# Times-V for two steps of the attention loop in every odd step, with a third buffer of exps

## The chip, the cores and the metric

The kernel runs on the 8 cores of one Trainium2 chip, each core on its own eighth of the query rows. The metric is the device time in microseconds (us) of the slowest core, as the median of several runs.

## The reference

One transformer layer over x of shape 1 x 2048 x 128, all in float32: x = x + attention(layernorm(x)), then x = x + ffn(layernorm(x)). Attention has 16 heads of 8 columns:

```
scores = q k^T / sqrt(8) + gate[i] * sum_r relation_probs[i, j, r] * logical_bias[h, r]
out    = softmax(scores) v;  out @ Wo.T + bo
```

The relation probabilities are a softmax over three classes for every pair (i, j), the gate is a sigmoid for each query and head. The feed-forward part is a router (128 to 64, layernorm, gelu, 8 experts, the best two kept and weighed) and 8 experts with a gated gelu (128 to 2 x 512 to 128).

## The kernel before

Each core has 256 own queries (two tiles of 128) and computes keys, values and relation probabilities against all 2048 tokens. A first part (to about 67 us) normalizes and transposes the tokens (xn, then xT), makes keys (kst), values (V), the relation probabilities and the first maxima. The attention loop follows (about 67 to 185 us), then the experts.

**The loop.** The queries are cut into 4 units of 64 (with two heads side by side that is 128 columns), the tokens into 16 tiles of 128: 64 steps k = 16 n + j, unit n, token tile j. Scores are held transposed: tokens on the partitions, and 1024 columns (16 heads x 64 queries) in two of the PSUM banks of psS; steps alternate between its two halves (k % 2). TensorE makes them in parts: `own_biases(k)` (line 1268, matmuls of line 1247, 8 of 48 rows x 64 columns), `products(k)` (line 1287, 8 of 64 rows x 128 columns, float16), and one step later `other_biases(k)` (again 8 of line 1247), whose last one tells ScalarE that the scores are there. All of these use one half of the array's rows each. ScalarE then takes the exp of 128 x 1024 scores into ET (`exps(k)`, line 670), and TensorE multiplies by the values (`times_v(k)`, line 1332): 8 float32 products with all 128 rows and 17 columns of the array, each recorded as two matmuls, 16 in all, into four column groups of psO (accumulated over the 16 steps of a unit).

**The order on TensorE** is written out by hand (lines 1473 to 1502). Step k is: other biases of step k-1, own biases and products of step k, then times-V of step k-2. In steps 2 to 44, which have them, two maxima of scores of a later unit (line 1197, 64 rows x 512 columns, into psM) are woven in by `scores_beside_maxima(k, n, p)`; VectorE reduces each (line 866). The unit's shift made from them goes through `shift_transpose` (j = 13). `outputs`, `out_transpose` and `out_project` of the unit before are at j = 2, 4 and 6, all even steps; the router's transposes and products for the first tile stand at k = 50, 52, 58 and 59, behind long chains of small VectorE instructions (lines 135 to 139 and 953 to 977).

**The waits.** `own_biases(k)` waits until exps(k-2) is done (line 1266), since it writes the same half of psS. `exps(k)` waits for the scores of k, and for times-V of k-2 (line 669), since it writes the same half of ET. `times_v(k)` waits for exps(k). ET is the tile xn, no longer needed as tokens: 2 x 1024 columns of float32. The transposed tokens xT (2048 columns) are last read by the values and the relation logits, ahead of the loop; its second half later takes raw expert weights. ScalarE's own order is exps(k), then what else belongs to step k: the second query tile's logarithms and exps of 128 x 1024 after steps 2, 4, 6, 8, 10, 12, 14 and 17 (lines 603 and 609), `copy_outputs` at j = 0 and `copy_transposed` at j = 3.

Of the kernel before, what the change touches and what calls it, by code (L numbers as in the profile page):

```python
# [18 lines left out]
ACT = mybir.ActivationFunctionType  # L19
AX_X = mybir.AxisListType.X  # L20

P = 128
# [6 lines left out]
NS = 512  # L29
# [52 lines left out]
def build(nc, x, consts, w1, w2, out):  # L82
# [5 lines left out]
    with ctx:  # L88
        def sb(name, shape, dt, c=ctx):
            return c.enter_context(nc.sbuf_tensor(name, shape, dt))  # L90

        def sem(name, c=ctx):
            return c.enter_context(nc.semaphore(name))

        psS = ctx.enter_context(nc.psum_tensor("psS", [P, 2, 2 * NS], F32))
        psO = ctx.enter_context(nc.psum_tensor("psO", [P, NS], F32))
        psM = ctx.enter_context(nc.psum_tensor("psM", [P, 2, NS], F32))
        psX = ctx.enter_context(nc.psum_tensor("psX", [P, NS], F32))
        banks = [psS[:, 0, 0:NS], psS[:, 0, NS:], psS[:, 1, 0:NS], psS[:, 1, NS:],
                 psO[:, :], psM[:, 0, :], psM[:, 1, :], psX[:, :]]  # L100

        cst = sb("cst", [P, N_CONST], F32)

        def C(name):
            return cst[:, AT[name]]

        xs = sb("xs", [P, T, D], F32)
        stats = sb("stats", [P, T, 6], F32)
        mv = sb("mv", [P, T, 2], F32)
        rstd = sb("rstd", [P, T], F32)  # L110
        var = sb("var", [P, T], F32)
        newton = sb("newton", [P, T], F32)

        layer(nc, sb, sem, locals())
# [74 lines left out]
def layer(nc, sb, sem, g):  # L189
    C, xs, banks, cst = g["C"], g["xs"], g["banks"], g["cst"]  # L190
    psS, psO, psM, psX = g["psS"], g["psO"], g["psM"], g["psX"]
    stats, mv, rstd = g["stats"], g["mv"], g["rstd"]
    p_dram, a_dram, w1, w2, out = g["p_dram"], g["a_dram"], g["w1"], g["w2"], g["out"]
    with ExitStack() as ctx:
        xn = sb("xn", [P, T, D], F32, ctx)
        ET = xn[:, :, :].rearrange("p (b t) d -> p b (t d)", b=2)
        xT = sb("xT", [P, S], F32, ctx)
        kst = sb("kst", [P, GROUPS, S], F16, ctx)
        V = sb("V", [P, T, H // VH, VW], F32, ctx)
        wqs = sb("wqs", [P, GROUPS, P], F32, ctx)  # L200
# [74 lines left out]
        s = {name: sem("a_" + name, ctx) for name in names}  # L275
# [44 lines left out]
        def hidden(n):  # L320

            rest, ft = divmod(n, FT)
            t, e = divmod(rest, E)
            return t, e, ft, rest
# [9 lines left out]
        with nc.Block() as block:  # L334
# [231 lines left out]
            def _(act):  # L566
# [98 lines left out]

                def exps(k):
                    act.wait_ge(s["scores"], k + 1)
                    if k >= 2:
                        act.wait_ge(s["av"], k - 1)
                    nc.scalar.activation(ET[:, k % 2, :], psS[:, k % 2, :], ACT.Exp).then_inc(s["exps"], 1)  # L670

                def copy_outputs(n):
                    act.wait_ge(s["av"], T * (n + 1))
# [54 lines left out]
                for k in range(STEPS):  # L728
                    n, j = divmod(k, T)
# [407 lines left out]
            def _(pe):  # L1137
# [78 lines left out]
                def two_maxima(n, p):  # L1216

                    one_maximum(n, p, 1)
                    one_maximum(n, p, 0)
# [6 lines left out]
                def shift_transpose(n):  # L1226

                    if n > 1:
                        pe.wait_ge(s["aT"], n - 1)
                        pe.wait_ge(s["y"], n // 2 - (n % 2 == 0))  # L1230
                    pe.wait_ge(s["sh"], GH * (n + 1))
                    for gr in range(GROUPS):
                        ins = nc.tensor.transpose(psX[:, gr * P:(gr + 1) * P], shpad[:, gr, :], C("ident"))
                    ins.then_inc(s["sh_ps"], 1)
# [33 lines left out]
                def own_biases(k):  # L1268

                    bias_waits(k)  # L1270
                    for block in range(UB):
                        for v in range(SIDES):
                            bias(k, block, v, True)

                def other_biases(k):

                    pe.wait_ge(s["own"], SIDES * (k + 1))
                    for block in range(UB):
                        for v in range(SIDES):
                            ins = bias(k, block, v, False)  # L1280
                    ins.then_inc(s["scores"], 1)
# [17 lines left out]
                def products(k):  # L1299

                    shift_ready(k)
                    for gr in range(GROUPS):
                        for v in range(SIDES):
                            product(k, gr, v)

                def scores_beside_maxima(k, n, p):

                    other_biases(k - 1)
                    one_maximum(n, p, 1)
                    bias_waits(k)  # L1310
                    for block in range(UB):
                        bias(k, block, 0, True)
                    shift_ready(k)
                    for gr in range(2):
                        product(k, gr, 0)
                    for block in range(UB):
                        bias(k, block, 1, True)
                        if block % 2 == 0:
                            product(k, 2 + block // 2, 0)
                    one_maximum(n, p, 0)  # L1320
                    for gr in range(GROUPS):
                        product(k, gr, 1)

                def times_v(k):
                    n, j = divmod(k, T)
                    pe.wait_ge(s["exps"], k + 1)
                    if j == 0 and n > 0:
                        pe.wait_ge(s["osb"], n)
                    for a in range(VP // VG):
                        for r in range(VG):  # L1330
                            at = a * VG + r
                            ins = nc.tensor.matmul(psO[32 * r:32 * r + VW, a * P:(a + 1) * P], V[:, j, at, :],  # L1332
                                                   ET[:, k % 2, at * P:(at + 1) * P], start=j == 0 and a == 0,
                                                   stop=j == T - 1, skip_group_check=True)
                    ins.then_inc(s["av"], 1)

                def outputs(n):
                    pe.wait_ge(s["osb"], n + 1)
                    if n >= 2 and n % 2 == 0:
                        pe.wait_ge(s["y"], n // 2)  # L1340
                    for a in range(VP // VG):
                        ins = nc.tensor.transpose(psX[:, a * P:(a + 1) * P], osb[:, a * P:(a + 1) * P], C("ident"))
                    ins.then_inc(s["o_ps"], 1)

                def out_transpose(n):
                    pe.wait_ge(s["attb"], n + 1)
                    nc.tensor.transpose(psX[0:VP * HD, 2 * P:3 * P], att[:, :, :].rearrange("p h d -> p (h d)"),
                                        C("ident")).then_inc(s["aT_ps"], 1)

                def out_project(t):  # L1350
                    pe.wait_ge(s["aT"], 2 * (t + 1))
                    wo = C("woT").rearrange("p (z d) -> p z d", z=GH)
                    for z in range(GH):
                        ins = nc.tensor.matmul(psX[:, 3 * P:], attT[:, z, :], wo[0:VP * HD, z, :], start=z == 0, stop=z == GH - 1)
                    ins.then_inc(s["y_ps"], 1)
# [117 lines left out]
                for k in range(STEPS):  # L1473
                    n, j = divmod(k, T)

                    pairs = PAIRS_AT[k]
                    if k > 1 and pairs:
                        scores_beside_maxima(k, *pairs[0])
                        pairs = pairs[1:]
                    else:  # L1480
                        if k > 1:
                            other_biases(k - 1)
                            own_biases(k)
                        products(k)
                        if k == 0:
                            other_biases(0)
                    for of, p in pairs:
                        two_maxima(of, p)
                    if k == 2:
                        pe.wait_ge(s["zero_o"], 1)  # L1490
                    if k > 1:
                        times_v(k - 2)
                    if n > 0 and j == OUTPUTS_AT:
                        outputs(n - 1)
                    if n > 0 and j == OUT_TRANSPOSE_AT:
                        out_transpose(n - 1)
                    if n > 0 and n % 2 == 0 and j == PROJECT_AT:
                        out_project(n // 2 - 1)
                    if n + 1 < UNITS and j == SHIFT_AT:
                        shift_transpose(n + 1)  # L1500
                    if k in beside:
                        beside[k](0)
# [12 lines left out]
                for n in range(2, HIDDEN):  # L1515
                    t, e, ft, to = hidden(n)
# [130 lines left out]
```

## Time and profile before

| what | value |
|---|---|
| median of 3 runs | 233.05 us (232.86 to 233.12) |
| the profiled execution's own time | 231.77 us |
| its span, slowest core (core 7) | 230.0 us |
| spans of the eight cores | 224.0 to 230.0 us |
| mean granted clock of TensorE, core 7 | 0.933 |
| TensorE matmul busy | 195.3 us, 85% |
| VectorE busy | 172.2 us, 75% |
| ScalarE busy | 144.0 us, 63% |

Names in the rows: PE is TensorE's matmul, PEld its weight load (which runs beside matmuls), DVE VectorE, ACT ScalarE, POOL GpSimd. L1332 is line 1332. A granted clock of 1.00 is 2.4 GHz, 0.50 is 1.2 GHz. Matmuls are pipelined: a row's duration reaches to the end of the last one's latency, so that rows of one engine overlap, and the starts are the better measure. ET is printed under the name of its tile, xn.

### The profile page before, as it was taken

The page shows a single profiled execution, that of the slowest core. Times are in us where ns is not written, and L with a number is a line of the kernel's source. Part 1 is how long each engine was busy: PE and PEld are TensorE (multiplying, and loading weights), DVE is VectorE, ACT ScalarE, POOL GpSimd, SP SyncE. Part 2 cuts the span into 40 slices and gives each one's busy share as a digit, 9 for nine tenths or more (in the row PEclk, how much of TensorE's full clock was granted, in tenths as well). Part 3 has the DMA queues.
Part 4 walks back from the last instruction along what each step waited for, and adds up shares of the span by engine and source line. Part 5 has one row for each costly group of instructions (what it writes and reads, how often), then busy time and mean ns, then how long its engine had stood idle before and what let it go on. Part 6 is the DMA issues. An engine that isn't in the chain of part 4 may idle for free.

```text
span 230.0 us, 7959 instructions; the slowest of 8 cores (224.0 to 230.0 us)
## 1 busy us (share of the span) xinstructions
PE 195.3 (85%) x3382; PEld 135.2 (59%) x3382; DVE 172.2 (75%) x423; ACT 144.0 (63%) x229; POOL 99.6 (43%) x101
## 2 busy tenths in 40 slices
PE   0079968799968999798999999977958999999995
PEld 0048424334234666565777777644736679999994
DVE  0597848867959679999999989794784357778663
ACT  2025893997781589786776667764634765655552
POOL 8920146193759946998200003692947003210000
PEclk9999997789996599999999999996795899999999
DMA  5800199019326642592464533324239300000000
GB/s 127 230 5 1 38 125 131 5 23 237 118 79 141 178 123 73 167 237 62 140 148 134 139 90 101 99 92 93 59 79 292 85 3 0 3 0 17 3 0 11
DMA packets 13395, 21.19 MB, mean 92 GB/s; under 512 B 3376, under 2 KB 5680, under 8 KB 12848
## 3 DMA queue, kind: packets, MB, share of 16 engines
q1 hardware_dynamic: 13216, 20.22, 35.3%
q10 hardware_dynamic: 144, 0.47, 1.0%
q8 instruction: 26, 0.43, 0.8%
q14 instruction: 9, 0.07, 0.1%
HBM read 14.72 MB, written 4.39 MB: 83 GB/s over the span
## 4 chain that ended last, share of the span: by engine, by line
PE 60%; DVE 27%; issue 4%; ACT 3%; DVEq 0%
PE psO L1332 12%; PE psS L1247 8%; PE psM L1414 6%; PE psS L1287 6%; DVE mx L866 6%; PE psM L1197 6%; PE psS L1401 5%; DVE mx L857 4%; PE psS L1181 4%; DVE newton L135 3%; DVE rstd L139 2%; DVE newton L137 2%; PE psM L1150 1%; PE psS L1168 1%; PE psO L1401 1%
## 5 line engine op out<-in xcount | busy, mean ns | idle before, releaser
L670 ACT ACTIVATE xn<-psS 128x1024 f32<-128x1024 f32 x64 | 65.2, 1024 | 32.8 <-PE psS L1247 32.5
L866 DVE TENSOR_REDUCE mx<-psM 128x1 f32<-128x512 f32 x96 | 61.6, 686 | 9.2 <-PE psM L1197 7.2
L1197 PE MATMUL psM<-kst,qb 64*128 64x512 f16 x128 | 48.9, 407 | 8.4 <-DVE mx L866 3.2
L1332 PE MATMUL psO<-xn,V 128*17 128x128 f32 x1024 | 44.2, 294 | 0.2
L1287 PE MATMUL psS<-qb,kst 64*128 64x128 f16 x512 | 38.6, 229 | 0.0
L1247 PE MATMUL psS<-acur,pst 48*128 48x64 f16 x768 | 31.8, 198 | 0.1
L1332 PEld LDWEIGHTS psO<-xn,V 128*17 128x17 f32 x1024 | 23.7, 101 | 9.5 <-issue 3.3
L1247 PEld LDWEIGHTS psS<-acur,pst 48*128 48x128 f16 x768 | 22.0, 99 | 11.7 <-issue 10.5
L1287 PEld LDWEIGHTS psS<-qb,kst 64*128 64x128 f16 x512 | 26.5, 101 | 0.1
L1197 PEld LDWEIGHTS psM<-kst,qb 64*128 64x128 f16 x128 | 11.8, 96 | 23.5 <-DVE mx L857 11.5
L857 DVE TENSOR_REDUCE mx<-psM 128x1 f32<-128x512 f32 x32 | 20.4, 685 | 6.2 <-PE psM L1197 5.9
L718 ACT ACTIVATE G<-psS,b1s 128x128 f32<-128x128 f32 x43 | 15.5, 368 | 10.2 <-DVE hid L1050 5.1
L1414 PE MATMUL psM<-pst,hid 128*128 128x128 f32 x128 | 21.1, 289 | 0.7 <-DVE xs L1063 0.3
L496 POOL TENSOR_TENSOR pp<-prob,pp 128x2048 f16<-128x2048 f32 (+1 forms) x5 | 16.5, 3299 | 9.6 <-ACT pp L619 9.3
L1401 PE MATMUL psS<-xp,prob 128*128 128x128 f16 x258 | 19.9, 219 | 0.0
L486 POOL TENSOR_TENSOR prob<-prob,ex 128x1024 f32<-128x1024 f32 x6 | 14.6, 2428 | 11.1 <-ACT ex L597 11.1
L1050 DVE SCALAR_TENSOR_TENSOR hid<-psS,b1s,G 128x128 f32<-128x128 f32 x43 | 14.6, 348 | 6.2 <-ACT G L718 5.4
L545 POOL TENSOR_SCALAR xs<-xs 128x1024 f32<-128x1024 f32 x4 | 4.2, 1050 | 31.0 <-DMA xs<-w 31.0
L1414 PEld LDWEIGHTS psM<-pst,hid 128*128 128x128 f32 x128 | 16.7, 191 | 1.4 <-issue 1.0
L1401 PEld LDWEIGHTS psS<-xp,prob 128*128 128x128 f16 x258 | 16.7, 98 | 0.6 <-issue 0.2
L1181 PE MATMUL psS<-xT,dJb 128*128 128x512 f32 x24 | 13.9, 690 | 0.0
L1145 PE MATMUL psX<-cst,xn 128*128 128x128 f32 x8 | 1.9, 356 | 12.3 <-DVE xn L768 12.3
(205 smaller groups left out, 321.9 us busy)
## 6 DMA issues: line engine op xcount, KB each, us to landing
p_parts<-pp SPq DMA_DIRECT2D x8, 512.0 KB, 5.5
pst<-p_parts SPq DMA_DIRECT2D x12, 256.0 KB, 3.4
xs<-w SPq DMA_DIRECT2D x8, 256.0 KB, 2.8
xT<-w SPq DMA_DIRECT2D x8, 256.0 KB, 4.2
kst<-pst SPq DMA_DIRECT2D x12, 128.0 KB, 4.3
pst<-p_parts SPq DMA_DIRECT2D x12, 128.0 KB, 3.0
xs<-x SPq DMA_DIRECT2D x4, 256.0 KB, 8.3
ex<-p_parts SPq DMA_DIRECT2D x4, 256.0 KB, 3.9
```

The costliest lines, as they stand in the source:

```text
L496: nc.gpsimd.tensor_tensor(a[:, first:end, 1, :], prob[:, t, c, first:end, :], a[:, first:end, 0, :], ALU.subtract).then_inc(s["lo"], classes)
L670: nc.scalar.activation(ET[:, k % 2, :], psS[:, k % 2, :], ACT.Exp).then_inc(s["exps"], 1)
L718: nc.scalar.activation(G[:, n % PACE, :], banks[X2_BANKS[n % PACE]][:, 0:P], ACT.Gelu_apprx_tanh, bias=b1s[:, e, FT + ft:FT + ft + 1], sca ...
L857: nc.vector.reduce_max(mx[:, m:m + 1], psM[:, m % 2, :], AX_X).then_inc(s["mxused"], 1)
L866: nc.vector.reduce_max(mx[:, m:m + 1], psM[:, v, :], AX_X).then_inc(s["mxused"], 1)
L1181: nc.tensor.matmul(banks[row % 4], dJb[:, r, :], xT[:, cols(c)], start=True, stop=True).then_inc(s["b_ps"], 1)
L1197: nc.tensor.matmul(out, qb[side, n, gr].rearrange("p z i -> p (z i)"), kst[side, gr, cols(c)], start=True, stop=True).then_inc(s["mxs"], 1)
L1247: return nc.tensor.matmul(score_bank(k, v).rearrange("p (h i) -> p h i", h=HPS)[:, :, at:at + IB], stacks[t, c][side, b, jj * P:(jj + 1) * P],
L1287: ins = nc.tensor.matmul(score_bank(k, v)[:, gr * P:(gr + 1) * P], kst[side, gr, j * P:(j + 1) * P], qb[side, n, gr].rearrange("p z i -> p ...
L1332: ins = nc.tensor.matmul(psO[32 * r:32 * r + VW, a * P:(a + 1) * P], V[:, j, at, :], ET[:, k % 2, at * P:(at + 1) * P], start=j == 0 and a ...
L1401: ins = nc.tensor.matmul(banks[bank][:, 0:P], w1p[:, e, wpart, here], xp[:, xpart, t, :], start=k == 0, stop=k == 2)
L1414: ins = nc.tensor.matmul(banks[SUM_BANK][:, 0:P], hid[:, to % 2, ft, :], w2s[:, e, ft, :], start=ft == 0, stop=ft == FT - 1)
```

## The change

ET becomes three buffers: the two halves of xn and, as the third, the first half of xT. exps(k) writes buffer k % 3 and waits only for times-V of k-3. TensorE does no times-V in even steps; in every odd step from 3 on it does two, of k-3 and of k-2. The wait for the zeroed psO moves to step 3. What follows the loop is as it was.

```diff
--- before.py
+++ after.py
@@ -193,8 +193,9 @@
     p_dram, a_dram, w1, w2, out = g["p_dram"], g["a_dram"], g["w1"], g["w2"], g["out"]
     with ExitStack() as ctx:
         xn = sb("xn", [P, T, D], F32, ctx)
-        ET = xn[:, :, :].rearrange("p (b t) d -> p b (t d)", b=2)
         xT = sb("xT", [P, S], F32, ctx)
+        halves = xn[:, :, :].rearrange("p (b t) d -> p b (t d)", b=2)
+        ET = (halves[:, 0, :], halves[:, 1, :], xT[:, 0:2 * NS])
         kst = sb("kst", [P, GROUPS, S], F16, ctx)
         V = sb("V", [P, T, H // VH, VW], F32, ctx)
         wqs = sb("wqs", [P, GROUPS, P], F32, ctx)
@@ -665,9 +666,9 @@
 
                 def exps(k):
                     act.wait_ge(s["scores"], k + 1)
-                    if k >= 2:
-                        act.wait_ge(s["av"], k - 1)
-                    nc.scalar.activation(ET[:, k % 2, :], psS[:, k % 2, :], ACT.Exp).then_inc(s["exps"], 1)
+                    if k >= 3:
+                        act.wait_ge(s["av"], k - 2)
+                    nc.scalar.activation(ET[k % 3], psS[:, k % 2, :], ACT.Exp).then_inc(s["exps"], 1)
 
                 def copy_outputs(n):
                     act.wait_ge(s["av"], T * (n + 1))
@@ -1330,7 +1331,7 @@
                         for r in range(VG):
                             at = a * VG + r
                             ins = nc.tensor.matmul(psO[32 * r:32 * r + VW, a * P:(a + 1) * P], V[:, j, at, :],
-                                                   ET[:, k % 2, at * P:(at + 1) * P], start=j == 0 and a == 0,
+                                                   ET[k % 3][:, at * P:(at + 1) * P], start=j == 0 and a == 0,
                                                    stop=j == T - 1, skip_group_check=True)
                     ins.then_inc(s["av"], 1)
 
@@ -1486,9 +1487,10 @@
                             other_biases(0)
                     for of, p in pairs:
                         two_maxima(of, p)
-                    if k == 2:
+                    if k == 3:
                         pe.wait_ge(s["zero_o"], 1)
-                    if k > 1:
+                    if k > 2 and k % 2 == 1:
+                        times_v(k - 3)
                         times_v(k - 2)
                     if n > 0 and j == OUTPUTS_AT:
                         outputs(n - 1)
```

## Rows read from the trace of the kernel before

**Rows 1.** The page, part 1: busy time, share of the span and instructions

```profile
PE 195.3 (85%) x3382; PEld 135.2 (59%) x3382; DVE 172.2 (75%) x423; ACT 144.0 (63%) x229; POOL 99.6 (43%) x101
```

**Rows 2.** Costliest groups (busy us, mean ns; idle before), and one row of the waits (total, times, longest)

```profile
L670 ACT ACTIVATE xn<-psS 128x1024 f32<-128x1024 f32 x64 | 65.2, 1024 | 32.8 <-PE psS L1247 32.5
...
PEld psS L1247 <- issue: 14.2, 60, 0.5
```

**Rows 3.** Timeline, 110 to 114 us: start us, us, engine, line, tiles, count

```profile
110.19 0.17 PEld L1247 LDWEIGHTS psS<-acur,pst 48*128 48x128 f16 x8 [0.21 <-issue]
...
110.53 1.02 ACT L670 ACTIVATE xn<-psS 128x1024 f32<-128x1024 f32 x1 [0.32 <-PE psS L1247]
...
110.74 0.22 PEld L1287 LDWEIGHTS psS<-qb,kst 64*128 64x128 f16 x4
...
111.07 0.63 PE L1332 MATMUL psO<-xn,V 128*17 128x128 f32 x16
...
111.63 0.17 PEld L1247 LDWEIGHTS psS<-acur,pst 48*128 48x128 f16 x8 [0.21 <-issue]
...
111.73 0.18 PEld L1247 LDWEIGHTS psS<-acur,pst 48*128 48x128 f16 x5
...
111.96 1.02 ACT L670 ACTIVATE xn<-psS 128x1024 f32<-128x1024 f32 x1 [0.41 <-PE psS L1247]
...
112.41 0.35 PEld L1332 LDWEIGHTS psO<-xn,V 128*17 128x17 f32 x16
...
112.97 0.17 PEld L1247 LDWEIGHTS psS<-acur,pst 48*128 48x128 f16 x8 [0.21 <-issue]
```

**Rows 4.** Timeline of steps 47 and 48, which have no maxima

```profile
149.13 1.94 ACT L670 ACTIVATE xn<-psS 128x1024 f32<-128x1024 f32 x2
...
150.27 0.20 PEld L1247 LDWEIGHTS psS<-acur,ex 48*128 48x128 f16 x8 [0.54 <-issue]
...
150.74 0.35 PEld L1332 LDWEIGHTS psO<-xn,V 128*17 128x17 f32 x16
```

**Rows 5.** Groups by line, 109 to 119 us, VectorE (busy us, mean ns, idle before)

```profile
L866 DVE TENSOR_REDUCE mx<-psM 128x1 f32<-128x512 f32 x14 | 9.0, 686 | 1.1 <-PE psM L1197 0.5
```

**Rows 6.** Line 1332, matmuls: duration ns min/median/max, first and last start us, forms

```profile
L1332 PE MATMUL psO<-xn,V x1024: 270/273/421, 75.3 to 184.4; 128*17 128x128 f32 x171
```

**Rows 7.** Timeline of ScalarE, exps of steps 40 and 42

```profile
140.17 1.02 ACT L670 ACTIVATE xn<-psS 128x1024 f32<-128x1024 f32 x1 [0.59 <-PE psS L1247]
...
142.95 1.02 ACT L670 ACTIVATE xn<-psS 128x1024 f32<-128x1024 f32 x1 [0.41 <-PE psS L1247]
```

**Rows 8.** Timeline of ScalarE, steps 5 to 11

```profile
83.39 1.96 ACT L670 ACTIVATE xn<-psS 128x1024 f32<-128x1024 f32 x2
...
92.03 1.01 ACT L670 ACTIVATE xn<-psS 128x1024 f32<-128x1024 f32 x1
```

**Rows 9.** Timeline of ScalarE at the router's two waits

```profile
157.71 1.02 ACT L670 ACTIVATE xn<-psS 128x1024 f32<-128x1024 f32 x1 [3.84 <-PE psS L1247]
...
171.88 0.26 ACT L696 ACTIVATE hu<-hu 128x64 f32<-128x64 f32 x1 [3.28 <-DVE hu L967]
```

**Rows 10.** Timeline at the half clock, two steps

```profile
77.72 1.05 PE L1332 MATMUL psO<-xn,V 128*17 128x128 f32 x16
...
78.70 0.24 PEld L1247 LDWEIGHTS psS<-acur,pst 48*128 48x128 f16 x8 [0.41 <-issue]
...
79.14 1.02 ACT L670 ACTIVATE xn<-psS 128x1024 f32<-128x1024 f32 x1 [0.41 <-PE psS L1247]
...
80.10 1.05 PE L1332 MATMUL psO<-xn,V 128*17 128x128 f32 x16
```

**Rows 11.** Windows: stretch, length, busy of PE, PEld, DVE, ACT, POOL, granted clock, DMA

```profile
95.00:105.00 10.00, 8.81 (x239) 6.48 (x240) 9.37 (x16) 7.85 (x10) 9.02 (x7) 1.00 0.74 188
...
147.00:157.00 10.00, 6.85 (x205) 4.58 (x203) 9.24 (x16) 5.77 (x7) 8.39 (x6) 0.97 0.24 80
...
156.50:163.30 6.80, 6.43 (x120) 4.43 (x124) 2.62 (x13) 3.77 (x6) 2.22 (x3) 0.50 0.47 112
```

## The prediction, made before the changed kernel was run

> **What bounds the kernel now.** I read the busy shares first, then the costliest groups and the waits, then the timeline of a few steps, and the windows last. TensorE is the busiest engine with 85% [rows 1]; that alone does not say that it sets the pace. The groups show ScalarE idle for 32.5 us in front of its 64 exps, always for the last score matmul, and the weight loads that open a step idle 14.2 us in 60 places with nothing to wait for [rows 2]. That last is the cost that the change goes after: it stands wherever the array turns from times-V (128 rows, 17 columns) to the biases (48 rows, 128 columns).
>
> The timeline shows one step closely [rows 3]. Steps begin (the x8 loads of line 1247) at 110.19, 111.63 and 112.97: lengths 1.44 and 1.34 us, 2.78 for two. Within the step that begins at 111.63 the own biases load from 111.73 on (0.10 after the start), the exp of the scores that were finished at the step's head starts at 111.96 (0.33 after) and lasts 1.02, times-V begins at 112.41 (0.68 after the own biases) and ends the step 0.56 later. Now the wait that matters: the own biases at 111.73 need the exps two steps back, which ran from 110.53 to 111.55. They came 0.18 us after that end. How much of this is slack is shown where the wait does bind [rows 4]: the first of two exps that start at 149.13 ends at 150.15, and the biases load at 150.27, after 0.54 idle. So 0.12 us is the way of the signal, and the slack in that step is 0.06 us. The path exps to own biases to times-V to other biases to exps is nearly closed already, although no view names it as the bound. VectorE is close too: 14 reductions in 10 us, 9.0 busy [rows 5].
>
> **What the change does, part by part.**
>
> *Fewer turns of the array.* In the step from 110.19 the last products load until 110.96 and times-V starts at 111.07 (0.11), and from times-V to the next biases it is 0.56 us [rows 3]. The 16 matmuls of one times-V take 0.63 [rows 3], the last of them its own 0.27 [rows 6]; so the starts cover 0.36 us. They come in four rounds over the four column groups, so three intervals make 0.36 and a round is 0.12. A second times-V right behind the first adds four rounds, 0.48 us. A merged pair therefore costs 0.56 + 0.48 and saves 0.11 + 0.56 - 0.48 = 0.19 us of TensorE's time. There are 31 pairs (odd steps 3 to 63): 5.9 us at most. The upper bound for one is the whole of both gaps, 0.21 + 0.11 = 0.32, the lower one 0.
>
> The Trainium skill names this cost ("TensorEngine Tiling (Array Packing)", Key Properties: changing the tiling mode drains TensorE); the trace agrees with the 0.21 us of idle loads at every such turn. By that rule alone the sum would be a gain.
>
> *The even step gets short.* Without times-V and its turn it is 1.34 - 0.56 - 0.11 = 0.67 us. But the exp whose scores were finished at its head starts 0.33 after the head, whatever is left out behind, and ends at 0.33 + 1.02 = 1.35; with the signal, 1.47. The next step's own biases want to start at 0.67 + 0.10 = 0.77. They wait 0.70 us, and behind them in TensorE's order stand the products, both times-V and the other biases that ScalarE waits for. The third buffer does not help: it frees exps from times-V, while this wait is for psS, which still has two halves. From the head of the even step: 1.47 to the own biases, 0.68 to times-V, 0.48 + 0.56 = 1.04 for the two, together 3.19 us against 2.78 now. So a clean pair of steps loses 0.41 us: 0.70 of wait less the 0.19 saved and the slack and unevenness of the two lengths. VectorE has four reductions in it, 9.0 / 14 = 0.64 each and 2.6 together, and does not add to this.
>
> *Where this counts.* The 31 pairs go by their odd step:
> - 21 to 27 and 41, 43: clean, 2.78 now (140.17 to 142.95 [rows 7] has the same length): 6 x 0.41 = +2.5.
> - 5 to 11: ScalarE has a third piece of 128 x 1024 in every pair and is the bound. From the exps of step 5 at 83.39 to those of step 11 at 92.03 is 8.64, 2.88 per pair [rows 8]. The new path of 3.19 is longer: 4 x 0.31 = +1.2. The three activations, 2.88 together, fit beside it.
> - 13 to 19 and 29 to 39, ten pairs: one of the two steps is lengthened by VectorE's shift, by outputs or by the transposes of j = 2, 4 and 6. These waits cover the new one in part. On the other side outputs and its followers stand in even steps, so their turn of the array stays. Bounds -0.19 (all covered) and +0.41 (nothing covered); I take +0.05 each, nearer to the lower one, as VectorE's chains are not changed: +0.5.
> - 45 to 57, seven pairs: they run up to the router's transposes, where ScalarE idles 3.84 us until TensorE has its tokens and 3.28 us for line 967 [rows 9]. VectorE's chain sets that end; what these pairs lose, at most 7 x 0.41 = 2.9 us, lies in those 7.1 us: 0. Were that cover gone, it would be 2.9 more.
> - 3, 59 and 61, at the half clock: times-V takes 78.70 - 77.72 = 0.98 [rows 10], the turn ahead about 0.20, the second times-V some 0.9. Removed 1.18, added 0.9. The exp starts 0.44 after the head and with the signal ends at 1.58; the own biases want to start at about 2.38 - 1.18 + 0.20 = 1.40 (2.38 is the step, from times-V at 77.72 to the next at 80.10). Wait 0.18, net -0.10: 3 x -0.1 = -0.3.
> - 63, at full clock and without maxima: 0.33 + 1.02 + 0.12 + (150.74 - 150.27 = 0.47 [rows 4]) + 1.04 = 2.98. The same path with one times-V is 2.50, the least that two such steps take now; between 0 and +0.48 I take +0.2.
>
> *The rest.* The three waits of exps on times-V never bind, before or after, as times-V comes before the other biases that they wait for: 0. The xT buffer is last read ahead of the loop and the raw weights use its other half: 0; if its place mattered, one exp in three would show another length than 1.02. copy_outputs at j = 0 waits for the last times-V of a unit, which stays in step j = 1: 0. No DMA is added or moved; SP and POOL wait on scores alone, which come later by the amounts above, and the weights they bring are used after 185 us.
>
> **Sum.** 2.5 + 1.2 + 0.5 + 0 - 0.3 + 0.2 = +4.1; I say +4.0. Against the profiled execution (231.77 us, span 230.0) that is 235.8. The median of the runs lies 1.28 above that execution, so the forecast is 233.05 + 4.0 = 237.0.
>
> **Rivals.**
> 1. *The turns decide, and the time falls.* This needs the wait for exps not to bind: either ScalarE's 1.02 us is covered by something in the even step, or the slack is larger than I read. It decides from a stall under 0.19 per pair. Price: -31 x 0.19 = -5.9, so 227.2 us. For it speak the 60 idle places [rows 2] and a TensorE at 85%. Against it: only 0.67 us of work is left where 1.47 must pass.
> 2. *No difference.* VectorE's maxima and chains take up more than I gave them: all ten mixed pairs give -0.19 (-1.9 in place of +0.5), and half of the ten clean and ScalarE-bound pairs' 3.7 is given back in front of the shifts. 4.0 - 2.4 - 1.9 = -0.3, within what counts as the same: 233.0 us. Against it: a reduction waits for its own max product, which stands in TensorE's order ahead of the delayed biases, and is late with them.
> 3. *Slower still, by the clock.* TensorE will idle some 0.7 in 3.2 us, so it is at work for 78% of a pair. A stretch with 88% kept the full level, one with 69% (0.97 granted) was followed by 6.8 us at half [rows 11]; 78% lies between. One such stretch inside the clean steps costs: pairs of 2 x 2.38 - 0.1 = 4.66 in place of 3.19, so 6.8 x (1 - 3.19 / 4.66) = 2.1 us; one makes 239.1, two 241.2. The Trainium skill says the same in its own way ("TensorE: Matmul & The Clock Gate", A second HAM failure mode: psum-queue depth-cycling): short idles between groups of matmuls, again and again, can bring the clock down. No row of the loop's steady part shows it, so its chance is small.
>
> That the change doesn't do what it says can be left out: the order of TensorE is written by hand, and the buffers are free.
>
> **How the numbers follow.** The forecast has 0.73, the clock 0.12, no difference 0.05, the gain 0.10. A measurement of this kernel can tell about 0.2%, 0.47 us, from no change. So slower 0.85, same 0.05, faster 0.10. The range: downward, the mixed pairs at -0.19 give 237.0 - 2.4 = 234.6, and a signal of 0 in place of 0.12 takes 1.2 more (ten pairs), 233.4; to take in the second rival it starts at 232.6. Upward, the mixed pairs at +0.41 give 240.6, and one stretch at the half clock 239.1; I end it at 241.0. Left out are the gain (0.10) and some 0.07 above.
>
> **What would show it.** In the timeline of the changed kernel at a steady place: even steps of about 0.7 us; own biases of odd steps 0.12 behind the end of an exp, with an idle time of 0.5 us or more on the weight loads in front of them; exps in twos, one right behind the other (0.92 apart, as the two of 1.94 in [rows 4]), then a gap to the next two, 3.2 us from pair to pair; the turns' idle places in line 1247 at about half their number. The waits should name ScalarE for PE L1247 some 15 to 25 times. I am wrong if pairs of steps take under 2.78 us there, if exps stay evenly spaced, or if the granted clock in 85 to 145 us is under 1.00.

## The result and the profile after

The changed kernel takes 235.3 us (median of 8 runs, 233.4 to 236.2) against 232.96 for the kernel before (8 runs): the ratio is 1.0096, with a 95% interval of 1.0051 to 1.0141, so 1.2 to 3.3 us slower. (In some executions of any kernel the chip is in a slower state; the ratios in this text leave those out, and of the profiles only that of run 1 is one.) Forecast were 237.0 and slower; the direction and the range held, the loss is somewhat over half of the 4.0 us forecast.

The timeline of the changed kernel at a steady place (core 5, two steps; L1248, L1198, L1333 and L867 are what lines 1247, 1197, 1332 and 866 were) answers to [rows 3]:

```profile
109.19 0.17 PEld L1248 LDWEIGHTS psS<-acur,pst 48*128 48x128 f16 x8 [0.21 <-issue]
...
109.53 1.99 ACT L671 ACTIVATE xn<-psS 128x1024 f32<-128x1024 f32 x2 [0.94 <-PE psS L1248]
...
109.74 2.48 DVE L867 TENSOR_REDUCE mx<-psM 128x1 f32<-128x512 f32 x4 [0.68 <-PE psM L1198]
110.16 0.17 PEld L1248 LDWEIGHTS psS<-acur,pst 48*128 48x128 f16 x8 [0.29 <-PE psS L1288]
...
110.48 0.09 PEld L1198 LDWEIGHTS psM<-kst,qb 64*128 64x128 f16 x1 [0.15 <-DVE mx L867]
...
110.61 0.17 PEld L1248 LDWEIGHTS psS<-acur,pst 48*128 48x128 f16 x5
...
111.08 0.09 PEld L1198 LDWEIGHTS psM<-kst,qb 64*128 64x128 f16 x1
...
111.41 0.35 PEld L1333 LDWEIGHTS psO<-xT,V 128*17 128x17 f32 x16
...
112.41 0.17 PEld L1248 LDWEIGHTS psS<-acur,pst 48*128 48x128 f16 x8 [0.21 <-issue]
```

An even step begins at 109.19, the odd one at 110.16, the next even one at 112.41: 0.97 + 2.25 = 3.22 us, where two steps took 2.78. The exps come in twos, as forecast. Both times-V take 112.41 - 111.41 = 1.00, so the second costs 0.44. Three things in these lines are to be seen. The even step does not last 0.67 us but 0.97, and its idle 0.29 has a name: the weight load of the other biases waits for the end of the products just before it. The own biases of the odd step load at 110.61, 0.06 after the first exp's end (109.53 + 1.02), but with no idle time of their own in front of them: the max product just ahead had waited 0.15 for VectorE. And VectorE, nearly always at work before [rows 5], works 2.48 us and is idle 0.68, in every pair:

```profile
112.95 2.48 DVE L867 TENSOR_REDUCE mx<-psM 128x1 f32<-128x512 f32 x4 [0.73 <-PE psM L1198]
116.17 2.48 DVE L867 TENSOR_REDUCE mx<-psM 128x1 f32<-128x512 f32 x4 [0.73 <-PE psM L1198]
```

The waits of the weight loads, total, times and longest, answer to the last of [rows 2]. In the kernel before:

```profile
PEld psM L1197 <- DVE mx L866: 6.9, 16, 1.1
...
PEld psS L1247 <- ACT xn L670: 0.5, 2, 0.3
...
PEld psS L1247 <- PE psS L1287: 0.3, 1, 0.3
```

In the changed one:

```profile
PEld psS L1248 <- issue: 7.9, 35, 0.4
PEld psM L1198 <- DVE mx L867: 7.4, 19, 1.0
PEld psS L1248 <- PE psS L1288: 7.0, 25, 0.4
...
PEld psS L1248 <- ACT xn L671: 1.7, 4, 0.5
...
PEld psS L1248 <- ACT xT L671: 1.4, 3, 0.5
```

The places with nothing to wait for went from 60 to 35. What came in their stead is above all the wait for TensorE's own products, from 1 place to 25. The wait of the biases for ScalarE is named in 7 places in place of 2, and not in the 15 to 25 of the forecast; that of the max products for VectorE in 19 in place of 16.

The window from 85 to 145 us shows TensorE's clock at the full level throughout (the row's last but two):

```profile
85.00:145.00 60.00, 54.83 (x1473) 41.25 (x1468) 49.13 (x89) 42.06 (x47) 24.10 (x15) 1.00 0.48 130
```

Where the time went, by the starts of exps in each core's timeline of ScalarE (mean of 16 cores: two profiled executions of either kernel; both ends of a stretch have the same parity, or the changed kernel is one times-V behind):

| stretch | before | after | difference | forecast |
|---|---|---|---|---|
| to exps 0 | 66.7 | 67.0 | +0.3 | 0 |
| exps 0 to 4 (half clock) | 13.1 | 12.3 | -0.7 | -0.1 |
| exps 4 to 44 | 64.5 | 68.1 | +3.6 | +4.2 |
| exps 44 to 63 | 35.7 | 34.9 | -0.8 | 0 |
| after exps 63 | 47.0 | 47.1 | +0.1 | 0 |
| span | 227.0 | 229.4 | +2.4 | +4.0 |

### The profile page after: what moved, and what is told of

It reads as the page before. It is cut to its first block, busy times and chain, and to the rows that moved or that the text cites. A ratio compares the mean times of both kernels' runs of the same rounds, so it can differ in the third digit from the quotient of the medians.

```text
span 232.9 us, 7958 instructions; the slowest of 8 cores (227.5 to 232.9 us)
## 1 busy us (share of the span) xinstructions
PE 194.9 (84%) x3382; PEld 138.4 (59%) x3382; DVE 167.3 (72%) x423; ACT 143.3 (62%) x229; POOL 99.6 (43%) x101
## 4 chain that ended last, share of the span: by engine, by line
PE 61%; DVE 23%; ACT 6%; issue 5%; DVEq 0%
PE psO L1333 13%; PE psS L1248 8%; PE psM L1198 8%; PE psS L1288 7%; DVE mx L867 7%; PE psM L1415 6%; PE psS L1402 5%; PE psS L1182 4%; DVE mx L858 4%; DVE newton L137 1%; PE psO L1402 1%; ACT xn L671 1%; PE psO L1190 1%; PE psM L1402 1%; DVE prob L847 1%
## 5 line engine op out<-in xcount | busy, mean ns | idle before, releaser
L867 DVE TENSOR_REDUCE mx<-psM 128x1 f32<-128x512 f32 x96 | 60.6, 684 | 14.6 <-PE psM L1198 14.3
L671 ACT ACTIVATE xn<-psS 128x1024 f32<-128x1024 f32 x43 | 43.6, 1024 | 23.5 <-PE psS L1248 23.4
L1198 PE MATMUL psM<-kst,qb 64*128 64x512 f16 x128 | 49.4, 413 | 8.6 <-DVE mx L867 4.3
L1288 PE MATMUL psS<-qb,kst 64*128 64x128 f16 x512 | 39.4, 225 | 2.8 <-issue 2.8
L1248 PE MATMUL psS<-acur,pst 48*128 48x64 f16 x768 | 32.2, 194 | 3.9 <-ACT xn L671 1.3
L671 ACT ACTIVATE xT<-psS 128x1024 f32<-128x1024 f32 x21 | 21.5, 1024 | 16.9 <-PE psS L1248 16.6
L1248 PEld LDWEIGHTS psS<-acur,pst 48*128 48x128 f16 x768 | 21.4, 96 | 14.6 <-PE psS L1288 5.9
L1288 PEld LDWEIGHTS psS<-qb,kst 64*128 64x128 f16 x512 | 26.0, 98 | 3.2 <-issue 3.2
L1198 PEld LDWEIGHTS psM<-kst,qb 64*128 64x128 f16 x128 | 11.8, 94 | 26.6 <-DVE mx L858 10.5
L1333 PE MATMUL psO<-xn,V 128*17 128x128 f32 x688 | 27.3, 293 | 0.1
L858 DVE TENSOR_REDUCE mx<-psM 128x1 f32<-128x512 f32 x32 | 20.5, 686 | 7.2 <-PE psM L1198 7.0
L1333 PEld LDWEIGHTS psO<-xn,V 128*17 128x17 f32 x688 | 18.1, 103 | 3.6 <-issue 0.6
L487 POOL TENSOR_TENSOR prob<-prob,ex 128x1024 f32<-128x1024 f32 x6 | 14.5, 2425 | 11.5 <-ACT ex L598 11.5
L546 POOL TENSOR_SCALAR xs<-xs 128x1024 f32<-128x1024 f32 x4 | 4.2, 1050 | 35.7 <-DMA xs<-w 35.7
L1182 PE MATMUL psS<-xT,dJb 128*128 128x512 f32 x24 | 14.6, 713 | 0.2 <-DVE qud L813 0.2
```

Source lines behind the costliest of these rows:

```text
L671: nc.scalar.activation(ET[k % 3], psS[:, k % 2, :], ACT.Exp).then_inc(s["exps"], 1)
L858: nc.vector.reduce_max(mx[:, m:m + 1], psM[:, m % 2, :], AX_X).then_inc(s["mxused"], 1)
L867: nc.vector.reduce_max(mx[:, m:m + 1], psM[:, v, :], AX_X).then_inc(s["mxused"], 1)
L1182: nc.tensor.matmul(banks[row % 4], dJb[:, r, :], xT[:, cols(c)], start=True, stop=True).then_inc(s["b_ps"], 1)
L1198: nc.tensor.matmul(out, qb[side, n, gr].rearrange("p z i -> p (z i)"), kst[side, gr, cols(c)], start=True, stop=True).then_inc(s["mxs"], 1)
L1248: return nc.tensor.matmul(score_bank(k, v).rearrange("p (h i) -> p h i", h=HPS)[:, :, at:at + IB], stacks[t, c][side, b, jj * P:(jj + 1) * P],
```

## Experiments

Theory, as the prediction had it: the own biases of odd steps wait for exps, since the even step is short. Rivals: the third buffer's place costs something; merging costs in another way. Each table entry of "pair" below is the time from one exps to the second next at a steady place (steps 21 to 27), "no maxima" that of steps 53 to 55; both are medians of 8 cores. The kernel before has 2.78 and 2.42, the changed one 3.22 and 2.86.

**1. The third buffer alone.** The changed kernel with one times-V in every step:

```diff
-                    if k > 2 and k % 2 == 1:
-                        times_v(k - 3)
-                        times_v(k - 2)
+                    if k > 1:
+                        times_v(k - 2)
```

> The third buffer alone, with one times-V in every step as in the kernel before. My theory (the wait of the own biases for exps, and not the buffer, costs the time): no difference from the kernel before, within 0.5 us, and pairs of steps of 2.78 us at a steady place. Rival (the place of the third buffer or the longer address pattern costs something): half or more of the 2.3 us, so at least +1.2 us.

Ratio to the kernel before 0.9999 (0.9964 to 1.0034), pair 2.78, no maxima 2.42. The steady steps are not touched by the buffer, and no cost of it shows in the whole time; the loss is in the grouping. (The wait for the zeroed psO is back in step 2 as well.)

**2. Both times-V ahead of the own biases.**

```diff
                     other_biases(k - 1)
                     one_maximum(n, p, 1)
+                    two_times_v(k)
                     bias_waits(k)
...
-                    if k > 2 and k % 2 == 1:
-                        times_v(k - 3)
-                        times_v(k - 2)
```

The same call stands ahead of `own_biases(k)` in the steps without maxima.

> The two times-V of an odd step stand ahead of its own biases instead of behind its products, so that they fill the time in which TensorE waited for ScalarE. My theory: the wait of 0.70 us shrinks to under 0.1, pairs of steps go from 3.22 us to between 2.6 and 2.8 (path: 1.47 us from the head of the even step to the second times-V, 0.56 for it, then own biases and products 0.6), and the time falls by about 4 us against the changed kernel, to 0.98 to 0.995 of the kernel before. Rival (merging itself costs, by the clock or by uneven exps): pairs stay above 3.0 us and the time above that of the kernel before.

A clear miss: 1.0285 (1.0241 to 1.0330), pair 3.46, slower than the change itself. ScalarE's wait was gone from in front of the own biases except for a turn of the array, and the pair grew. The timeline of VectorE says where:

```profile
109.36 2.53 DVE L867 TENSOR_REDUCE mx<-psM 128x1 f32<-128x512 f32 x4
112.85 2.51 DVE L867 TENSOR_REDUCE mx<-psM 128x1 f32<-128x512 f32 x4 [0.97 <-PE psM L1198]
116.31 2.51 DVE L867 TENSOR_REDUCE mx<-psM 128x1 f32<-128x512 f32 x4 [0.95 <-PE psM L1198]
```

Its idle time rose from 0.7 to 0.96 us. A pair of steps has four max products for its four reductions, but psM has two banks; the next products cannot be made early, and a block of 1.0 us of times-V leaves VectorE with nothing to reduce. This is read from the timeline; the order was not run with short reductions. It also puts the products of the odd step right ahead of the other biases, and so makes a second bare place of the wait seen above, here with 0.43 idle:

```profile
112.93 0.17 PEld L1248 LDWEIGHTS psS<-acur,pst 48*128 48x128 f16 x8 [0.43 <-PE psS L1288]
```

In the steps without maxima the same order gives 2.58, better than the change's 2.86 though not than 2.42.

**3 and 4. Short exps, in either kernel.** This leaves out the exp of half of the scores:

```diff
-nc.scalar.activation(ET[:, k % 2, :], psS[:, k % 2, :], ACT.Exp)
+nc.scalar.activation(ET[:, k % 2, 0:NS], psS[:, k % 2, 0:NS], ACT.Exp)
```

and the same in the changed kernel.

> The kernel before, with exps on 512 of the 1024 columns (0.51 us in place of 1.02; the other columns of ET keep old values, so half of the weights are left out). This is the base for the next run. Both theories: little change in the steady steps, as TensorE and VectorE with 2.6 us for two steps stand right behind; pairs of steps 2.6 to 2.78.

> The changed kernel with exps on 512 of the 1024 columns. My theory: the path from the head of the even step to the own biases is 0.33 + 0.51 + 0.12 = 0.96 us, the wait falls from 0.70 to about 0.2, and a pair takes 0.96 + 0.68 + 1.04 = 2.68; against the same cut of the kernel before it is the same or faster, by 0 to 3 us. Rival (the loss comes from something else than the wait for exps): pairs stay near 3.2 us and it is slower than the run before it by the same 2 us or more.

An exp now takes 0.60 us. On the kernel before: 0.9952 (0.9915 to 0.9990), pair 2.78, no maxima 2.25. On the changed kernel: 1.0050 (1.0016 to 1.0083), pair 3.22 still, no maxima 2.43 in place of 2.86. So with maxima the wait for exps alone does not set the pair, against my theory; without maxima it does. The timeline of the changed kernel with short exps shows the max products waiting:

```profile
110.11 0.17 PEld L1248 LDWEIGHTS psS<-acur,pst 48*128 48x128 f16 x8 [0.29 <-PE psS L1288]
...
110.43 0.09 PEld L1198 LDWEIGHTS psM<-kst,qb 64*128 64x128 f16 x1 [0.15 <-DVE mx L867]
...
111.03 0.09 PEld L1198 LDWEIGHTS psM<-kst,qb 64*128 64x128 f16 x1 [0.21 <-DVE mx L867]
...
111.36 0.35 PEld L1333 LDWEIGHTS psO<-xT,V 128*17 128x17 f32 x16
```

**5 to 8. Short reductions, and both.** To separate the two paths I shortened the loop's reductions, alone and with the exps (the shift is then made from half of the tokens):

```diff
-nc.vector.reduce_max(mx[:, m:m + 1], psM[:, v, :], AX_X)
+nc.vector.reduce_max(mx[:, m:m + 1], psM[:, v, 0:NS // 2], AX_X)
```

> The kernel before, with the loop's reductions of maxima over 256 of the 512 columns (some 0.42 us in place of 0.69; the shift then comes from half of the tokens). Base for the next run. All theories: pairs of steps at a steady place 2.69 to 2.78 us, set by TensorE's own work, time within 2 us of the kernel before.

> The changed kernel with the same short reductions. With short exps its steady pairs had stayed at 3.22 us, so the wait for exps alone does not set them. Theory now: two paths of nearly one length close in a pair, the own biases' wait for exps (3.19 by the sum of the prediction) and the wait of the second max product of the odd step for VectorE, which stands idle during both times-V. Then short reductions alone change little: pairs of 3.15 to 3.22. Rival A (only the reductions bind): pairs fall to 2.6 to 2.8. Rival B (neither binds, the merged times-V themselves are slow): 3.22 here and in the next but one run too.

> The kernel before with short exps and short reductions, the base for the next run. Pairs of 2.6 to 2.78 us in the steps with maxima, 2.25 in those without.

> The changed kernel with short exps and short reductions. Two-paths theory: both are off, and the saved turn of the array shows: pairs of 2.55 to 2.8 us (2.78 less 0.2 at the best), at most those of the base, and a time up to 4 us under it. Rival A: the same as in the run with short reductions alone. Rival B: 3.22.

| steady pair, us (ratio to the kernel before, 95% interval) | kernel before | changed kernel |
|---|---|---|
| as it is | 2.78 | 3.22 (1.0096, 1.0051 to 1.0141) |
| short exps | 2.78 (0.9952, 0.9915 to 0.9990) | 3.22 (1.0050, 1.0016 to 1.0083) |
| short reductions | 2.69 (0.9916, 0.9878 to 0.9954) | 3.07 (0.9942, 0.9908 to 0.9976) |
| both | 2.69 (0.9922, 0.9894 to 0.9951) | 2.75 (0.9887, 0.9818 to 0.9956) |

What follows rests on the pairs. The whole times tell the two columns apart in the first two rows only. With both shortened they can't be used for it at all: the part after exps 63, 47.0 us in either kernel, then takes 53.0 and 51.7 us (means of 8 cores), and on one core TensorE idles 8.8 us in front of an expert product, for something that the profile doesn't name. A faster loop is given back there.

Two paths stand side by side: VectorE's sets 3.22, and when it is off, ScalarE's sets 3.07 (under the 3.15 to 3.22 expected). The longer one covers the other, so that short exps alone change nothing. In the kernel before, too, short reductions take 0.09 off a pair with maxima and short exps nothing. The run with short reductions shows ScalarE's path bare: head of the even step at 110.08, own biases at 111.49, times-V at 112.16, next head at 113.16, that is 1.41 + 0.67 + 1.00.

```profile
110.08 0.17 PEld L1248 LDWEIGHTS psS<-acur,pst 48*128 48x128 f16 x8 [0.21 <-issue]
...
111.05 0.17 PEld L1248 LDWEIGHTS psS<-acur,pst 48*128 48x128 f16 x8 [0.29 <-PE psS L1288]
...
111.49 0.17 PEld L1248 LDWEIGHTS psS<-acur,pst 48*128 48x128 f16 x5 [0.24 <-ACT xn L671]
...
112.16 0.79 PEld L1333 LDWEIGHTS psO<-xn,V 128*17 128x17 f32 x32 [0.24 <-issue]
113.16 0.17 PEld L1248 LDWEIGHTS psS<-acur,pst 48*128 48x128 f16 x8 [0.21 <-issue]
```

With both paths off, the saved turn of the array should have shown, with a pair no longer than the base's. It doesn't: 2.75 against 2.69. The timeline of that run names the third wait, alone now:

```profile
113.11 0.17 PEld L1248 LDWEIGHTS psS<-acur,pst 48*128 48x128 f16 x8 [0.21 <-issue]
...
114.08 0.17 PEld L1248 LDWEIGHTS psS<-acur,pst 48*128 48x128 f16 x8 [0.29 <-PE psS L1288]
...
114.86 0.79 PEld L1333 LDWEIGHTS psO<-xn,V 128*17 128x17 f32 x32
115.86 0.17 PEld L1248 LDWEIGHTS psS<-acur,pst 48*128 48x128 f16 x8 [0.21 <-issue]
```

The odd step is 115.86 - 114.08 = 1.78, which is 1.34 with 0.44 for the second times-V; the even one is 0.97, which is the 0.67 of the prediction and 0.30 more. Saved are 0.67 - 0.44 = 0.23 us, spent 0.29.

**9. Work put into the bare seam**, that is, between the last products of an even step and the other biases behind them, where no times-V stands any more. The second max product of even steps behind the last products:

```diff
+                    if k % 2:
+                        one_maximum(n, p, 0)
                     for gr in range(GROUPS):
                         product(k, gr, 1)
+                    if k % 2 == 0:
+                        one_maximum(n, p, 0)
```

> As the changed kernel with short exps and short reductions (steady pairs 2.75 us, base 2.69), but in even steps the second max product stands behind the last products, in front of the next step's other biases. In that place TensorE stood idle for 0.29 us in every even step, since other biases wait for the end of the products and no times-V lies between. Theory: that bare seam eats the saved turn of the array; with work in it a pair takes 2.5 to 2.62 us. Rival (the seam is no cost of its own): 2.75 or more.

Pair 2.73 (steps 23 to 27): a miss. The max product works in the other half of the rows, beside the last products, and did not fill the seam; the idle time there was still 0.23 us. The edit was no test of the seam, and nothing follows from it.

**10. The even step's worth, measured by itself.** The kernel before, short exps and reductions, and times-V left out in even steps (those tokens' part of the sums is missing):

```diff
-                    if k > 1:
+                    if k > 1 and k % 2:
                         times_v(k - 2)
```

The count of finished times-V, the wait of exps for it, and the first product of each unit are changed to suit.

> The kernel before with short exps and reductions (pairs 2.69 with maxima, 2.25 without), and times-V left out in even steps altogether, one in each odd step (half of the sums over tokens are missing). It measures what an even step is worth without times-V. By the prediction's sum it takes away 0.56 + 0.11 = 0.67, so pairs of 2.02 us. With the bare seam of 0.29: 2.31 us, if nothing else binds.

Pair 2.31 us (from steps 21, 24 and 25; in the two pairs between, with a median of 2.69, seven of the eight cores take longer at a granted clock of 1.00; on core 0 TensorE stands idle there ahead of the own biases of step 24, for something that the profile doesn't name), as the theory with the seam had it, and not 2.02: taking one times-V and its turn out of a step saves 2.69 - 2.31 = 0.38 us, not 0.67. Without maxima the pair went from 2.25 to 2.00 only, which was not followed up. The loads that open steps, at a steady place:

```profile
101.40 0.17 PEld L1247 LDWEIGHTS psS<-acur,pst 48*128 48x128 f16 x8 [0.21 <-issue]
...
102.37 0.17 PEld L1247 LDWEIGHTS psS<-acur,pst 48*128 48x128 f16 x8 [0.29 <-PE psS L1287]
...
103.71 0.17 PEld L1247 LDWEIGHTS psS<-acur,pst 48*128 48x128 f16 x8 [0.21 <-issue]
```

**11 and 12. Both kernels once more**, for the stretches that depend on the core.

> The kernel before once more, for eight more cores by stage. The time from exps 44 to exps 50 depends on VectorE's chain of small instructions for the router's tokens, 3.4 to 8.9 us long on the cores of either kernel. Theory: that length is a lottery (how many of the small instructions meet a long GpSimd instruction), the same spread here; rival: it is longer before than after because of the change.

> The changed kernel once more. Steady pairs of 3.22 us again; by the theory exps 4 to 44 take 3.5 to 4.2 us more than in the kernel before on every core, and the rest of the difference (steps 0 to 4, 44 to 63) differs from core to core by as much as it is. Ratio to the kernel before 1.005 to 1.015.

The ratios are 0.9994 (0.9957 to 1.0030) and 1.0056 (1.0012 to 1.0100). Exps 4 to 44 take 64.1 us (mean of 8 cores, 64.8 in the first profile) and 68.0 (68.2): +3.4 in the first profiles and +3.8 in these, about the 3.5 to 4.2 expected. VectorE's chain for the router's tokens (from line 917 to line 926) lasts 3.3 to 9.4 us on the eight cores of the kernel before (3.4 to 8.9 in the first profile), and 2.9 to 7.8 (3.5 to 8.9) after. The four means are 5.8, 6.2, 4.8 and 5.7: the spread within a kernel is far larger than any difference between them, so these cores show no effect of the change on it. What makes it short or long was not tried.

## Why the prediction was right, and where it was not

*The turn of the array.* 0.19 us forecast per pair, 0.23 measured (0.11 + 0.56 - 0.44). The mechanism and the size were right, as far as the sum of the pieces goes; no run shows a steady pair that became shorter by it. The Trainium skill ("TensorEngine Tiling (Array Packing)", Key Properties) states that a change of tiling mode drains the array, and the 0.23 us agrees with it.

*The length of the even step.* This step of the prediction failed: 0.67 us was the sum, 0.97 is the measurement. I took times-V for work that could be lifted out with its own time. It also stood between the last products and the other biases that wait for them, and its 0.56 us hid the 0.29 of that wait. The wait was in the code (line 1277) and I named no cover for it. With it the grouping has no gain left even where exps and reductions are shortened: 2.75 against 2.69 (runs 7 and 8), and 0.38 for a lifted times-V in place of 0.67 (run 10).

*The path through exps.* Right as a mechanism, 0.12 us too long: 3.19 forecast, 3.07 measured bare in run 6. The signal takes 0.06 in place of 0.12, and the second times-V 0.44 in place of 0.48. The 0.12 was read at the head of step 48 [rows 4], where the own biases wait for more than exps (a new unit begins there: lines 1257 to 1266); where the profile names ScalarE for such a load, in either kernel, it is 0.05 to 0.06. With that the slack in the kernel before was 0.12 and not 0.06. In the steps without maxima it is what binds: 2.86 and, with short exps, 2.43. Of the signs that I named, the exps in twos, 3.2 us from pair to pair, and about half the idle turns came; the even step of 0.7 us, the 0.5 us of idle time in front of the own biases at a steady place, and 15 to 25 waits that name ScalarE did not. The last two were the sign that in the steps with maxima another path bound.

*"VectorE does not add to this."* Failed. I compared its work (2.6 us) with the pair (3.19) and found room. But its max products come from TensorE in order and only two at a time; from the head of the even step it is 0.55 to the first reduction, 1.3 for two, then the odd step's second max product at 1.89 after the head, times-V 0.33 later and 1.00 long: 3.22. That is the path that sets the pair. The sum's 0.41 per clean pair, against 0.44 measured, owes its accuracy in part to the two paths being nearly of one length; with mine alone the pair is 3.07, as run 6 has it, and 0.29 in place of 0.44 us lost. That part of the agreement is luck.

*Where it counts.* Exps 4 to 44: +4.2 forecast, +3.6 measured. The first four steps, at the half clock, gained 0.7 in place of 0.1; that is only put off, since an even exps finds the changed kernel one times-V behind (0.98 us at that clock [rows 10]). It is paid back at the end. Exps 44 to 63: 0 forecast, -0.8 measured, in spite of that payment. These two terms are the ones that were mis-sized: together they came out 1.4 us under the forecast, exps 4 to 44 another 0.6, and the parts outside the loop took 0.4 more than nothing. The -0.8 by itself is no more than chance can give: the 16 cores of the kernel before took 30.9 to 39.2 us for that stretch, those of the changed one 31.5 to 38.2.

*The clock* (rival 3) went the other way. Between exps 44 and 63 the cores spent a mean of 11.5 and 11.9 us at the half level in the two profiles of the kernel before, and 6.6 and 6.8 in those of the changed one. The pairs of runs 3 and 4, 5 and 6, and 7 and 8 go the same way: 11.5 and 8.2, 11.5 and 8.6, 9.0 and 7.7 (run 1, 8.5, is left aside). Over the 32 cores of the two kernels, a core took some 0.45 us more for this stretch for each us at the half level. By that (an estimate from a fit to those cores) the clock gave back about 2.3 us, and without it the grouping would have lost 1.5, give or take 0.6, there, where I had put 0. What in the grouping goes with less time at the half level was not shown, and single cores lie between 0.1 and 17.1 us. In run 10, where TensorE had the least to do in a step, the mean granted clock of the cores was lowest, 0.887 to 0.901 against 0.917 to 0.947 in the kernel before.

*The rivals of the other side.* The gain (rival 1) needed the exps' wait not to bind. With short exps it did not bind, and the change still lost as much, 1.0050 against 0.9952, to VectorE's path; with that one off too, the bare wait was left. So its condition was not enough. No version beat the kernel before with all of the work in it; the one that helped most in steps without maxima (run 2, 2.58) is still slower there than one times-V per step (2.42).

## What to carry to other kernels

Before work is moved out of a place in an engine's order, look at both of its neighbours: if the second waits for the first, the work was the cover of that wait, and only the rest of its time can be saved (here 0.38 of 0.67 us). Grouping saves turns but makes bursts; an engine that is fed through a small number of buffers can stand idle through a burst, as VectorE did here, and comparing its busy time with the new period does not show that. When two paths are suspected, shorten each alone and both together: short exps alone changed nothing here, short reductions alone took 0.15 off the pair, both together 0.47. And look at a stretch as well as at the whole: a faster loop can be given back behind it.

## What the runs showed of the hardware that was not expected

- A weight load that must wait for a product just issued by TensorE itself stands idle for 0.29 us first in the steady steps, at the full clock (25 places with 7.0 us in total in the changed kernel, the longest 0.4), more than at a turn of the array between times-V and the biases (0.21 idle). That it is the wait is what the profile names; the loop was not run without it.
- Small VectorE instructions on 128 x 1 elements take 0.16 us or up to 2.0 us. In the kernel before, between 147.9 and 157 us, with long GpSimd instructions beside them, the groups show means of 0.7 to 1.0; that GpSimd is the cause was not tried.

```profile
148.74 0.16 DVE L135 TENSOR_TENSOR newton<-rstd 128x1 f32<-128x1 f32 x1
...
149.96 2.14 POOL L549 TENSOR_TENSOR prob<-xT,prob 128x1024 f16<-128x1024 f32 x1
150.11 2.00 DVE L135 TENSOR_TENSOR newton<-rstd 128x1 f32<-128x1 f32 x1
...
L135 DVE TENSOR_TENSOR newton<-rstd 128x1 f32<-128x1 f32 x3 | 3.0, 1013 | 0.1
L139 DVE SCALAR_TENSOR_TENSOR rstd<-newton,rstd 128x1 f32<-128x1 f32 x3 | 2.3, 765 | 0.1
L137 DVE SCALAR_TENSOR_TENSOR newton<-newton,var 128x1 f32<-128x1 f32 x3 | 2.1, 692 | 0.1
```
